# Graph layer and selective feed-forward: output from two queues, one run for the forward fold, products moved behind the last sum

### Which function is being tuned?

```python
def gnn(feat, ...):                                    # feat = layernorm(x), x is 6250 x 256, float32
    # 206250 edges src -> dst, each of one of 16 types
    proj = einsum('ni,rio->rno', feat, W)              # Wf, Wb: 16 x 256 x 256
    m = (proj[etypes, src_idx] + bias) * norm_per_edge # norm: 1 / number of edges into dst_idx
    forward, backward = segment_sum(m, dst), segment_sum(m', src)
    s = feat @ loop_weight
    return s + s + self_bias + forward + backward

def ffn(x, ...):                                       # x is 1 x 6250 x 256
    weights = x @ wr + br
    sel = the K_TOP = 3124 rows with the largest weights
    y = gelu(x[sel] @ w1 + b1) @ w2 + b2               # hidden width 1024
    return x with weights[sel] * y added at the selected rows

x = x + gnn(layernorm(x))
x = x + ffn(layernorm(x))
```

### What was edited?

Output blocks alternate between the queues of SyncE and ScalarE. The forward fold is 49 instructions in a row without a loop, and each counts by itself toward the zeroing of its chunk. In the last backward pass the products of the second-last block (NB - 2) are left out of the tiles and run behind the last of them, into a bank of their own; TensorE then turns the last block. The last block's products stand between counting rounds 0, 1 and 2. A Newton step has two instructions where it had four, with the constant factors gathered at the end. Three small instructions move ahead or behind others.

```diff
--- before.py
+++ after.py
@@ -220,6 +220,7 @@
         ps_t = bank[6]
         ps_s = bank[7]
         ps_y = ps_t[:, KC * P:KC * P + D]
+        last_y = {NB - 2: bank[1][:, 0:D], NB - 1: bank[2][:, 0:D]}
         ps_rank = ps_s[:, D:D + 4 * NB]
 
         names = ("x_first x_second dst_in x_in src_in type_in bias_in wf_in wf_late wb_in loop_in ffn_in const_ready dve_chain stats_ready "
@@ -349,9 +350,8 @@
             sp.dma_start(w2_sb, w2.rearrange("(c p) o -> p c o", p=P)).then_inc(S["ffn_in"], 16)
 
             with sp.Fori(0, (NB - 1) // 2) as i:
-                for a in range(2):
-                    sp.wait_ge(S["fin_ready"], 2 * i + a + 2)
-                    sp.dma_start(out[bass.ds(i * 2 * P + a * P, P), :], h[:, bass.ds(2 * i + a, 1), :].rearrange("p a d -> p (a d)")).then_inc(out_done[a], 16)
+                sp.wait_ge(S["fin_ready"], 2 * i + 2)
+                sp.dma_start(out[bass.ds(i * 2 * P, P), :], h[:, bass.ds(2 * i, 1), :].rearrange("p a d -> p (a d)")).then_inc(out_done[0], 16)
             sp.wait_ge(S["fin_ready"], NB + 1)
             sp.dma_start(out[(NB - 1) * P:N, :], h[0:LAST, NB - 1, :]).then_inc(out_done[0], 16)
             sp.wait_ge(out_done[0], ((NB - 1) // 2 + 1) * 16)
@@ -509,7 +509,7 @@
             project_out(2 * NB - 1, None, (2 * NB - 1) % 2, NB - 1)
 
             with act.Fori(0, NB // CHUNK) as c:
-                act.wait_ge(S["folded"], c + 1)
+                act.wait_ge(S["folded"], (c + 1) * CHUNK)
                 a_.activation(acc[:, bass.ds(c * CHUNK, CHUNK), :].rearrange("p b c -> p (b c)"),
                               iota_f[:, 0:1].broadcast_to([P, CHUNK * (D + 1)]), ACT.Copy).then_inc(S["zeroed"], 1)
             def finish_rank(k):
@@ -529,6 +529,10 @@
                     one_hots(i + 1, half)
             for k in (NB - 2, NB - 1):
                 finish_rank(k)
+            with act.Fori(0, (NB - 1) // 2) as i:
+                act.wait_ge(S["fin_ready"], 2 * i + 3)
+                act.dma_start(out[bass.ds(i * 2 * P + P, P), :], h[:, bass.ds(2 * i + 1, 1), :].rearrange("p a d -> p (a d)")).then_inc(out_done[1], 16)
+            act.wait_ge(out_done[1], ((NB - 1) // 2) * 16)
 
         @block.vector
         def _(dve):
@@ -1000,6 +1004,7 @@
                 link(v.tensor_copy(loose_i[:, bass.ds(total, MOST - E // P)], ends_sort))
 
             dve.wait_ge(S["bias_in"], (KC + 6) * 16)
+            link(v.tensor_scalar(thr[:, 2:3], small_i[:, 0:1], float(LAST), None, ALU.is_lt))
             prepare_ranks()
 
             for i in range(ROW_PASSES):
@@ -1067,24 +1072,17 @@
                 link(v.reciprocal(inv[:, :], inv[:, :]))
                 link(v.tensor_tensor(inv[:, :], inv[:, :], has[:, d, :], ALU.mult))
 
-            def fold_sums(c):
-
-                rows = [h[:, bass.ds(c * CHUNK + b, 1), :].rearrange("p a d -> p (a d)") for b in range(CHUNK)]
-                step(*[v.scalar_tensor_tensor(
-                    out=rows[b], in0=acc[:, bass.ds(c * CHUNK + b, 1), 0:D].rearrange("p a d -> p (a d)"),
-                    scalar=inv[:, bass.ds(c * CHUNK + b, 1)], in1=rows[b], op0=ALU.mult, op1=ALU.add) for b in range(CHUNK)])
-                return rows
-
             dve.wait_ge(S["restored"], 3 * 16)
             fold_scales(0)
-            with dve.Fori(0, NB // CHUNK) as c:
-                fold_sums(c)
-                end_steps()
-                v.tensor_copy(padn[:, 3:4], iota_f[:, 0:1]).then_inc(S["folded"], 1)
-
+            for b in range(NB):
+                v.scalar_tensor_tensor(out=h[:, b, :], in0=acc[:, b, 0:D], scalar=inv[:, b:b + 1], in1=h[:, b, :],
+                                       op0=ALU.mult, op1=ALU.add).then_inc(S["folded"], 1)
+
+            dve.wait_ge(S["folded"], NB)
             dve.wait_ge(S["zeroed"], NB // CHUNK)
             inv1, has1, neg1, rstd1, tmp1 = (lt[:, n:n + 1] for n in range(5))
             stats1, mv1 = lt[:, 8:14], lt[:, 16:18]
+            parts1 = (lt[:, 18:19], lt[:, 19:20])
 
             def finish_rank(k, blk, n):
 
@@ -1110,13 +1108,16 @@
                 elif n == 7:
                     step(v.tensor_scalar(neg1, mv1[:, 0:1], -1.0, None, ALU.mult),
                          v.tensor_scalar(var1, var1, 1.0, EPS, ALU.mult, ALU.add))
-                    step(v.tensor_scalar(tmp1.bitcast(I32), var1.bitcast(I32), 1, None, ALU.logical_shift_right))
+                    step(v.tensor_scalar(tmp1.bitcast(I32), var1.bitcast(I32), 1, None, ALU.logical_shift_right),
+                         v.tensor_scalar(parts1[0], var1, 0.25, None, ALU.mult),
+                         v.tensor_scalar(parts1[1], var1, 0.0625, None, ALU.mult))
                     step(v.tensor_scalar(rstd1.bitcast(I32), tmp1.bitcast(I32), -1.0, float(0x5F3759DF), ALU.mult, ALU.add))
                 elif n < NORM_AT:
-                    step(v.tensor_tensor(tmp1, rstd1, rstd1, ALU.mult))
-                    step(v.tensor_tensor(tmp1, tmp1, var1, ALU.mult))
-                    step(v.tensor_scalar(tmp1, tmp1, -0.5, 1.5, ALU.mult, ALU.add))
-                    step(v.tensor_tensor(rstd1, rstd1, tmp1, ALU.mult))
+                    part = (var1, *parts1)[n - 8]
+                    step(v.scalar_tensor_tensor(out=tmp1, in0=rstd1, scalar=part, in1=rstd1, op0=ALU.mult, op1=ALU.mult))
+                    step(v.scalar_tensor_tensor(out=rstd1, in0=tmp1, scalar=-3.0, in1=rstd1, op0=ALU.add, op1=ALU.mult))
+                    if n == NORM_AT - 1:
+                        step(v.tensor_scalar(rstd1, rstd1, -0.125, None, ALU.mult))
                 elif n == NORM_AT:
                     if not isinstance(k, int) or k > 0:
                         dve.wait_ge(S["late_turned"], k)
@@ -1126,13 +1127,15 @@
                     step(v.tensor_tensor(hb, hb, xh[:, 1, :], ALU.add))
                     end_steps()
 
-            def keep_rank(k, blk):
+            def score_rank(k, blk):
 
                 dve.wait_ge(S["wt_done"], k + 1)
-                v.tensor_scalar(wts[:, bass.ds(blk, 1)], ps_s[:, bass.ds(k, 1)], br_sb[:, 0:1], 0.0, ALU.add, ALU.add).then_inc(S["y_kept"], 1)
+                return v.tensor_scalar(wts[:, bass.ds(blk, 1)], ps_s[:, bass.ds(k, 1)], br_sb[:, 0:1], 0.0, ALU.add, ALU.add)
+
+            def keep_rank(k, blk, y=ps_y):
+
                 dve.wait_ge(S["y_done"], k + 1)
-                v.tensor_tensor(acc[:, bass.ds(blk, 1), 0:D].rearrange("p a d -> p (a d)"), ps_y, bias_bc[:, 3, :],
-                                ALU.add).then_inc(S["y_kept"], 1)
+                return v.tensor_tensor(acc[:, bass.ds(blk, 1), 0:D].rearrange("p a d -> p (a d)"), y, bias_bc[:, 3, :], ALU.add)
 
             def next_ranks(i):
 
@@ -1150,7 +1153,8 @@
                         if finishing and t in (0, 1, 3):
                             dve.wait_ge(S["added"], TILES * i + t + 5)
                         if finishing and t == 0 and keeping:
-                            keep_rank(i - PASSES - 2, kept)
+                            score_rank(i - PASSES - 2, kept).then_inc(S["y_kept"], 1)
+                            keep_rank(i - PASSES - 2, kept).then_inc(S["y_kept"], 1)
                             dve.wait_ge(S["y_kept"], 2 * (i - PASSES))
                         if finishing and t > 0:
                             finish_rank(i - PASSES - 1, ended, t)
@@ -1171,11 +1175,12 @@
             _, (kept, ended) = nc.values_load_multi_w_load_instructions(
                 blk_i[0:1, 0, HALF:HALF + 2], engines=(mybir.EngineType.DVE,), min_val=0, max_val=NB - 1,
                 skip_runtime_bounds_check_because="places in a list of the blocks")
-            keep_rank(NB - 2, kept)
+            score_rank(NB - 2, kept).then_inc(S["y_kept"], 1)
             for n in range(1, NORM_AT + 2):
                 finish_rank(NB - 1, ended, n)
-            dve.wait_ge(S["wt_done"], NB)
-            link(v.tensor_scalar(wts[:, bass.ds(ended, 1)], ps_s[:, NB - 1:NB], br_sb[:, 0:1], 0.0, ALU.add, ALU.add))
+            link(v.memset(thr[:, 0:1], 0.0),
+                 v.tensor_scalar(steps_f[:, 0:WAYS], iota_f[:, 1:WAYS + 1], 1.0, None, ALU.mult))
+            link(score_rank(NB - 1, ended))
             wt_i = wts[:, :].bitcast(I32)
 
             link(v.tensor_scalar(key_i[:, 0, :], wt_i, 31, None, ALU.arith_shift_right))
@@ -1186,9 +1191,7 @@
             link(v.tensor_copy(key_f[:, :, :], key_i[:, :, :]))
 
             link(v.tensor_scalar(key_f[:, 0, NB - 1:NB], key_f[:, 0, NB - 1:NB], 1.0, None, ALU.add))
-            link(v.tensor_scalar(thr[:, 2:3], small_i[:, 0:1], float(LAST), None, ALU.is_lt))
             link(v.tensor_scalar(key_f[:, 0, NB - 1:NB], key_f[:, 0, NB - 1:NB], thr[:, 2:3], -1.0, ALU.mult, ALU.add))
-            link(v.tensor_scalar(steps_f[:, 0:WAYS], iota_f[:, 1:WAYS + 1], 1.0, None, ALU.mult))
             rounds = 0
             for phase in range(2):
                 if phase == 1:
@@ -1198,8 +1201,8 @@
                          v.tensor_scalar(tie[:, 2, :], key_f[:, 1, :], 1.0, None, ALU.add))
```

(34 more changed lines are left out.)

### What does the profiler show before the change?

One profiled execution on the slowest core, in us unless ns is written; L12 is line 12 of the kernel. 1 busy time (PEld: TensorE's weight loads), 2 busy tenths in 40 slices (PEclk: granted clock), 3 DMA queues, 4 the chain that ended last, 5 costly groups with the idle time before them and its releaser, 6 DMA issues.

```text
span 5058.0 us, 74006 instructions
## 1 busy us (share of the span) xinstructions
PE 4172.0 (82%) x13090; PEld 2328.8 (46%) x13090; DVE 3087.9 (61%) x8565; ACT 2249.5 (44%) x5149; POOL 3187.1 (63%) x3338
## 2 busy tenths in 40 slices
PE   8999988777777877878887688888888888888883
PEld 4444435444444444444444355555555555555552
DVE  7999967665666666777543455555545455554555
ACT  3444444444444444435444444444444444444440
POOL 0000017777777777777777777777777777777771
PEclk9999999999999999999999787777777777777775
DMA  6333344444444454445554633333333333333333
GB/s 202 152 152 151 149 169 152 152 152 154 152 145 153 158 158 157 150 157 159 170 166 152 150 99 104 105 105 105 105 105 105 105 105 105 105 105 105 105 104 70
DMA packets 222251, 676.74 MB, mean 134 GB/s; under 512 B 59461, under 2 KB 90243, under 8 KB 197050
## 3 DMA queue, kind: packets, MB, share of 16 engines
q0 software_dynamic: 159264, 435.11, 30.9%
q1 hardware_dynamic: 62874, 240.59, 12.2%
HBM read 460.93 MB, written 214.54 MB: 134 GB/s over the span
## 4 chain that ended last, share of the span: by engine, by line
PE 39%; DMA 23%; POOL 17%; issue 10%; DVE 7%; DVEq 2%; POOLq 1%; ACT 1%; SPq 0%; ACTq 0%
PE bank L1282 17%; PE bank L1341 16%; POOL g_mem L397 14%; DMA g_mem<-table_f,rows_i 13%; DMA stage<-table_b,rows_i 4%; DMA g_mem<-table_b,rows_i 4%; DVE acc_mem L921 3%; POOL stage L397 3%; PE bank L1415 2%; PE bank L1408 2%; DMA w_mem<-table_b,rows_i 1%; DVE h_mem L725 1%; DVEq L911 1%; ACT oh_mem L451 0%; DVEq L921 0%
## 5 line engine op out<-in xcount | busy, mean ns | idle before, releaser
L921 DVE TENSOR_TENSOR acc_mem<-bank,acc_mem 128x257 f32 x3318 | 1410.8, 425 | 1764.5 <-PE bank L1341 1266.3
L1341 PE MATMUL bank<-g_mem,oh_mem 128*128 128x257 f32 x4984 | 1879.1, 486 | 610.0 <-DMA g_mem<-table_f,rows_i 309.1
L397 POOL DMA_INDIRECT g_mem<-table_f,rows_i x1659 | 1610.4, 971 | 1146.4 <-issue 891.1
L1341 PEld LDWEIGHTS bank<-g_mem,oh_mem 128*128 128x128 f32 x4984 | 956.1, 224 | 1635.1 <-DVE acc_mem L921 766.0
L1282 PE MATMUL bank<-w_mem,xts 128*128 128x512 f32 x3136 | 1450.1, 602 | 8.6 <-ACT stage L468 8.1
L451 ACT ACTIVATE oh_mem<-iota_f,loc_f 128x128 f32<-128x128 f32 x3332 | 993.2, 388 | 592.0 <-DVE loc_f L889 592.0
L468 ACT ACTIVATE stage<-bank 128x512 f32<-128x512 f32 x784 | 461.6, 594 | 1290.3 <-PE bank L1282 1277.8
L397 POOL DMA_INDIRECT g_mem<-table_b,rows_i x833 | 790.8, 949 | 261.5 <-issue 181.9
L1282 PEld LDWEIGHTS bank<-w_mem,xts 128*128 128x128 f32 x3136 | 597.0, 194 | 576.1 <-issue 543.6
L397 POOL DMA_INDIRECT stage<-table_b,rows_i x730 | 692.6, 949 | 222.4 <-issue 153.5
L1341 PE MATMUL bank<-stage,oh_mem 128*128 128x257 f32 x1460 | 467.9, 419 | 95.5 <-DMA stage<-table_b,rows_i 50.0
(11 more groups left out here) (231 smaller groups left out, 1891.3 us busy)
## 6 DMA issues: line engine op xcount, KB each, us to landing
table_f<-stage SPq DMA_DIRECT2D x98, 1024.0 KB, 3.9
table_b<-stage SPq DMA_DIRECT2D x98, 1024.0 KB, 4.4
g_mem<-table_f,rows_i POOLq DMA_INDIRECT x1659, 2.8
g_mem<-table_b,rows_i POOLq DMA_INDIRECT x833, 2.7
stage<-table_b,rows_i POOLq DMA_INDIRECT x730, 2.8
out<-h_mem SPq DMA_DIRECT2D x48, 128.0 KB, 1.7
w_mem<-in_wf SPq DMA_DIRECT2D x4, 1024.0 KB, 9.8
w_mem<-in_wb SPq DMA_DIRECT2D x2, 2048.0 KB, 13.7
```

The lines of the kernel that those rows point to most:

```text
L397: g.indirect_dma_start(rows[:, s, 0:D], None, table, bass.IndirectOffsetOnAxis(rows_i[:, half, t:t + 1], 0)).then_inc(done, 16)
L921: v.tensor_tensor(to, ring[t % 4][:, 0:D + 1], to, ALU.add).then_inc(S["added"], count)
L1341: te.matmul(ring[t % 4][:, 0:D + 1], onehot[:, half, s, :], rows[:, at, :], start=True, stop=True).then_inc(S["mm_done"], count)
```

### How long did it take before?

| | before |
|---|---|
| median of 3 runs | 5056.6 us |
| profiled execution, its own time | 5059.74 us |
| profiled execution, span | 5058.0 us |
| busy PE / DVE / ACT / POOL | 82% / 61% / 44% / 63% of the span |
| chain that ended last | PE 39%, DMA 23%, POOL 17%, issue 10%, DVE 7% |
| granted TensorE clock, mean | 0.877 |
| forward fold, first to last instruction with the zeroing | 2877.64 to 2903.99 us |
| last backward addition ends | 4966.04 us |
| last fold on DVE | 5014.05 to 5033.67 us |
| output stores issued | 5014.75 to 5053.93 us |

### What was predicted before the run?

The prediction took one queue's 48 output stores (38.67 us) to set the end. Output 18, fold 4.8 and tail 1.5 summed to 24.3 us off 5056.6, giving 5032 us, between 5026 and 5043.

### What happened to the run time?

Change in run time: -0.22%.

| | before | after |
|---|---|---|
| median of 20 runs each | 5058.04 us | 5046.55 us (5044.12 to 5051.22) |
| ratio | | 0.9978, 95% interval 0.9972 to 0.9984 |
| profiled span | 5058.0 us | 5045.0 us |
| last fold begins, to the end of the span | 43.95 us | 27.00 us |
| forward fold begins, to the first gather of the second backward pass | 40.26 us | 45.61 us |

The kernel is faster by 11.5 us, and 24.3 us were forecast; 5046.55 us lies above the range of 5026 to 5043 us. Rows of the table with a distance are read from the two profiled executions.

The account below looks back on a forecast made before the run.

Parts of the forecast that it names:

- The output: Final stores: two queues of 24 or 25 stores need about 20 us where one took 38.67; 18 us off.
- The forward fold: VectorE's fold in one run takes 19.7 us, so the last zeroing ends at 2899.2, not 2903.99: 4.8 us less.
- its worst case for this step: Forward fold: later gathers swallow its gain; with shared store limit and half-clock products, 5063 us in all; slower had chance 0.02.
- The tail: End of the last backward pass through the first count: product moves, shorter Newton steps and moved instructions net 1.5 us off.
- The first term: Tail, last pass: taking the products out gives about 1 us, though TensorE was waiting for a gather there as well.
- The second term: Tail, before the last block's turn: VectorE saves about 1 us, but moved products on TensorE take back about 2 us.
- The third term: Tail: first count no longer waits for eight hidden products (1.52 us), and small instructions leave the chain: 1.5 us off.

### Why was the prediction wrong?

The main cause of the gain is the output from two queues: with nothing else changed it took the kernel from 5062.02 to 5045.43 us on one chip, ratio 0.9963. The main cause of the shortfall is the forward fold in one run of 49 instructions. It was counted as a gain of 4.8 us and became a loss of 5.35 us in the trace, because it kept GpSimd from issuing a gather for 15.53 us. With VectorE stopping for its own result after every 7 blocks, and nothing else altered, the kernel took 5038.16 us, 23.9 us under the kernel before on that chip; 24.3 us were forecast for the change as it is. In that kernel's trace the three terms are 17.0 us for the output, 4.25 for the fold and 2.05 for the tail, where 18, 4.8 and 1.5 were forecast.

Point by point, in the profiled executions of the kernel before and after, whose spans differ by 13.0 us:

- **The output, forecast 18 us, measured 16.95: held.** One queue had issued a store every 0.81 us with the transfers at share 0.47 and 160 GB/s; it waited for VectorE once, before its first store, and between the stores for nothing that the profile shows. Two queues take 21.31 and 21.48 us for 24 stores each, 0.89 us a store, not 0.81, so they still end 2.5 and 3.2 us behind VectorE's run of 19.48 us and not with it. The share rose to 0.87 and the rate to 287 GB/s. The Trainium skill says in "DMA: Bandwidth & Descriptors", under "Rules for kernel authors", that spreading transfers over several issuing engines doesn't help bandwidth and saves issue time only. The trace agrees in that time between the issues was what there was to save; the rate rose all the same, from 160 to 287 GB/s, as one queue had left the transfers half idle.
- **The forward fold, forecast 4.8 us less: the failed step.** The prediction took the shorter fold as a pure gain, as GpSimd stood still for 7.72 us behind it; it had no term for what VectorE's unbroken run would do to GpSimd's gathers, and its worst case for this step was that the gain is lost. The fold did become shorter: the first addition comes 23.00 us behind the fold's start, not 28.10. What was missing is that GpSimd's gathers in this stretch depend on VectorE's pauses. In the kernel before, VectorE stopped its folds for 0.7 us after every 7, with only a small copy in between, and GpSimd got through a gather every 1.25 to 1.6 us. Without the pauses three gathers got through, and the fourth stayed for 15.53 us, until 0.8 us after VectorE's run. The first gather of the second backward pass moved from 40.26 to 45.61 us behind the fold's start, and from there on the gathers follow one another every 1.25 us without a longer pause, so the delay stays. The same held gather (13.95 us) appears when only the fold of the kernel before is changed, and is gone when a stop is put behind every 7 folds; then that first gather comes at 36.01 us, 4.25 us earlier than before. The difference between the forecast and what came in this term is 10.15 us, most of the 11.3 us that the spans fall short.
- **The tail, forecast 1.5 us, measured 3.55: direction right, size too small.** The first term took the products out of the last pass, for 1 us; from the last gather to the last addition 2.15 us were gained. Among the six kernels traced, the three with the old tail and the three with the new one scatter by up to 1.6 us here, and their means differ by 2.2 us. The second term set 1 us saved on VectorE (shorter Newton steps, one addition moved) against 2 us lost to the moved products; together they came to nothing. VectorE has the last block normalized 7.34 us behind the last addition, where it took 8.32, but TensorE is still at the second-last block's 16 moved products and turns the last block 8.47 us behind that addition, exactly as before. The third term was 1.5 us for the first count, which no longer waits for eight products, and for small instructions moved away; from the turn to the last fold 1.4 us were gained: 1.9 up to the return of the first count, and 0.5 given back behind it. No run changed the tail alone, so these shares are read from traces only.
- **What the sum didn't have.** In the two kernels with a held gather, the 48 passes between the second pass's first gather and the last gather take 2034.6 and 2034.7 us, in the four others 2032.5 to 2033.5; this is 1.7 us between before and after. It lies in the gathers themselves, of 0.9501 us on average in the kernel after against 0.9489 in the kernel before, and not in waits. The fold began 0.5 us later. Why either happens stays open.

In numbers: +0.5 + 5.35 + 1.7 - 2.15 - 1.4 - 16.95 = -13.0 us. The fold's 10.15 us alone would have brought 5032 to 5042 us, just inside the range; the stores' missing 1.05 us, the 1.7 and 0.5 us of the last point, and a median before that was 1.4 us higher over 20 runs than over 3 took it out, the better tail notwithstanding.

### What carries over to other kernels?

Pauses of an engine can be what lets another one work. Before the pauses are taken out of a run of VectorE instructions, look in the trace at what GpSimd issues beside it: its gathers may need those gaps, and here a wait for VectorE's own result after every 7 instructions (0.13 us each) was enough to keep them going. And where a chain of equal stores sets the end, compare the time per store with the transfers' share: 0.81 us a store at a share of 0.47, with no wait between the stores, left room that a second queue used (21.5 us of stores instead of 38.7).

### What did the runs show of the hardware?

- A run of 49 `scalar_tensor_tensor` instructions, all float32, with both tensors in SBUF, held GpSimd's indirect DMA for 15.53 and 13.95 us in two kernels. With stops of about 0.13 us after every 7 of them no gather took over 1.22 us; with pauses of 0.7 us, in the kernel before, none over 1.28 us. In the two kernels with the unbroken run the hold began only with the fourth or fifth gather of the run, 4.8 and 6.4 us after its start; why the first ones pass, and how long a run may be, wasn't tried.
- The Trainium skill describes in "SBUF — State Buffer", under "Who interferes with whom", ports that VectorE and GpSimd share, for which a VectorE instruction with two SBUF inputs contends with a GpSimd instruction that reads SBUF. The traces agree in that the held instruction ends just behind the run. No run here looked at the ports themselves, so this cause of the hold is cited, not shown. The section also reports a probe in which `tensor_tensor` did not stall a DMA; here `scalar_tensor_tensor` did hold an indirect one. The Trainium skill calls the pair an exclusive lock that is held for an instruction; what the traces show is a hold over some 37 instructions in a row (14.7 us at 0.40 us each).
- Each store of 128 KB took 0.81 us of its queue when one queue issued them, and 0.89 us on each of two queues side by side. Whether the 0.89 us come from the queues or from transfers near full (share 0.87) was not tried.
- A wait of VectorE for its own last instruction cost 0.13 us: 0.75 us for 6 stops within the run, 6.21 us for 48.
